# Heads of two selective scans written out, and the second of them run in 1024-wide units in place

## What was changed

- `antialiased` copies the selector matrices during its last loop, and the block `selectors` is gone.
- `scan2`: the first group's projections are written out ahead of the loop. They go to separate PSUM banks (`early_dt` and `early_b` in the second input bank, C in the output bank), VectorE does the elementwise work of the first group that GpSimd did, and one early state spread uses the `early_dt` bank. The clearing of `fore` and `aft` is cut to the columns that stay zero. The last unit is summed and multiplied on VectorE in place of an accumulating DMA and GpSimd.
- `scan3`: rewritten in 128 units of 1024 columns (one unit is one whole sequence for one block of states), without a carry. The feed is made in place in PSUM, the product with C in place in `state` (a ring of 4 units). The spreads use 64 rows, those of the input of one unit issued alternately with those of the decay of the next. The Dp term is added by matmuls with `place`, and ScalarE copies the result out. The first two groups are written out, with their elementwise work on VectorE, and the last unit is multiplied on VectorE.
- The other groups of 512 columns keep their elementwise work on GpSimd, in slots of one unit each.

```diff
@@ -654,7 +659,7 @@
             skewed(pool, PAIRS, UN, PEEL, body)
-def antialiased(nc, consts, x, xt):
+def antialiased(nc, consts, x, xt, selr, ysel):
...
+                if j == 8:
+                    dve.wait_ge(scan_in, 16)
+                    dve.tensor_copy(selr[:, 0:8 * P], scan["sel"][:, 0:8 * P]).then_inc(copied, 1)
...
-def selectors(nc, consts, selr, ysel):
...
-            dve.tensor_copy(selr[:, 0:16 * P], c["sel"]).then_inc(copied, 1)
-            dve.tensor_copy(selr[:, 16 * P:], c["seln"]).then_inc(copied, 1)
-            dve.tensor_copy(ysel[:], c["ysel"]).then_inc(copied, 1)
+        early_dt, early_b = ps_u[1][:, 0:N], ps_u[1][:, N:2 * N]
...
+            pe.matmul(ps_m[:], c["wxp"][:, 0:P], xt[:, 0:N], start=True, stop=True).then_inc(xp_ps, 8)
+            pe.wait_ge(ready, 5)
+            pe.wait_ge(xp_done, 8)
+            pe.matmul(early_dt, wdt[:], xp[:], start=True, stop=True).then_inc(dt_ps, 8)
+            pe.matmul(early_b, c["wb"], xp[:], start=True, stop=True).then_inc(b_ps, 8)
+            pe.matmul(ps_y[:], c["wc"], xp[:], start=True, stop=True).then_inc(c_ps, 8)
+            pe.wait_ge(hi_b, 8)
+            pe.matmul(early_b, negid[:], parts_b[:, 0, 0], start=False, stop=True,
+                      skip_group_check=True).then_inc(b_rest, 8)
...
+                    if isinstance(q, int) and q == 0 and i == 1:
+                        bank = early_dt
+                        pe.wait_ge(relu_done, 8)
...
+            act.wait_ge(xp_ps, 8)
+            act.activation(xp[:].rearrange("p (n t) -> p n t", t=TOK),
+                           ps_m[:].rearrange("p (t n) -> p n t", t=TOK), ACT.Copy).then_inc(xp_done, 8)
...
+            act.wait_ge(b_ps, 8)
+            act.activation(parts_b[:, 0, 0], early_b, ACT.Copy).then_inc(hi_b, 8)
+            act.wait_ge(b_rest, 8)
+            act.activation(parts_b[:, 0, 1], early_b, ACT.Copy).then_inc(lo_b, 8)
+            act.wait_ge(delta_done, 8)
+            act.activation(parts_d[:, 0, 0], delta[:], ACT.Copy).then_inc(hi_d, 8)
...
+                if isinstance(p, int) and p == UNITS - 1:
+                    dve.wait_ge(ahead_done, UNITS)
+                    dve.wait_ge(back_done, UNITS)
+                    dve.tensor_tensor(ahead[:, v % 4], ahead[:, v % 4], back[:, v % 4], ALU.add).then_inc(last_sum, 1)
...
+                    dve.wait_ge(y_part, UNITS - 2)
+                    dve.tensor_tensor(prod[:, 1], ahead[:, v % 4], cs[:, v % 8 // 2].rearrange("p i n -> p (i n)"),
+                                      ALU.mult).then_inc(last_done, 1)
+                if not (isinstance(s, int) and s < 8):
+                    return
+                if s == 4:
+                    dve.wait_ge(grown_done, 8)
+                    dve.tensor_tensor(ex[:], ex[:], one[:], ALU.subtract).then_inc(off_done, 8)
+                    dve.wait_ge(off_done, 8)
...
-            for t in (fore, aft):
-                pool.memset(t[:], 0.0).then_inc(zeroed, 1)
+            pool.memset(fore[:, :, :, 0:1], 0.0).then_inc(zeroed, 1)
+            pool.memset(aft[:, :, :, TOK - 1:TOK], 0.0).then_inc(zeroed, 1)
...
-        parts = m.sb("r_parts", [P, 2, 3, 2, N], F32R)
-        decay = m.sb("r_decay", [P, 2, Q4, N])
-        state, prod = m.sb("r_state", [P, 2, Q4, N]), m.sb("r_prod", [P, 2, Q4, N])
-        carry = m.sb("r_carry", [P, Q4, Q4])
-        bs, cs = m.sb("r_bs", [P, 2, Q4, N]), m.sb("r_cs", [P, 2, Q4, N])
...
+        delta, du, ex, one, ln = (m.sb("r_" + t, [P, N]) for t in ("delta", "du", "ex", "one", "ln"))
+        parts_d, parts_u, parts_bc = (m.sb("r_parts" + t, [P, 2, 2, 2 * N], F32R) for t in ("d", "u", "bc"))
+        decay, state = (m.sb("r_" + t, [P, 4, 2 * N]) for t in ("decay", "state"))
+        bs, cs = (m.sb("r_" + t, [P, 2, 2, 2 * N]) for t in ("bs", "cs"))
+        ps_d, ps_u = m.banks("r_pd", 1, (P, 2 * N))[0], m.banks("r_pu", 2, (P, 2 * N))
+        ps_m, ps_y = (m.banks("r_p" + t, 1)[0] for t in "my")
...
+        LAG_B, LAG_E, LAG_D, LAG_A, LAG_P, LAG_Y, LAG_V = 12, 16, 17, 18, 19, 20, 21
+        EARLY = 16
+        early = (ps_m[:], ps_y[:]), (ps_u[1][:, 0:N], ps_u[1][:, N:2 * N])
...
+                p, e = s - LAG_D, s - LAG_E
+                if live(p, UNITS):
+                    half, _, q, g = cells(u - LAG_D)
+                    if (u - LAG_D) % 16 == 0:
+                        pe.wait_ge(lo_u, p + 16)
+                    wait(pe, scanned, p - 1)
+                    jobs.append((ps_u[(u - LAG_D) % 2], parts_u[:, half], q, g, u_rep))
+                if live(e, UNITS):
+                    half, _, q, g = cells(u - LAG_E)
+                    if (u - LAG_E) % 16 == 0:
+                        pe.wait_ge(lo_d, e + 16)
+                    wait(pe, decayed, e)
+                    jobs.append((ps_d, parts_d[:, half], q, g, d_ps))
+                for chunk in range(2):
+                    for part in range(2):
+                        for bank, parts, q, g, done in jobs:
+                            rows, at = slice(q // 2 * 64, q // 2 * 64 + 64), slice(chunk * N, (chunk + 1) * N)
+                            mm = pe.matmul(bank[:, at], selr[rows, (4 * q + g) * P:(4 * q + g + 1) * P],
+                                           parts[rows, part, at], start=(part == 0), stop=(part == 1),
+                                           tile_position=(q // 2 * 64, 0))
+                            if chunk == 1 and part == 1:
+                                mm.then_inc(done, 1)
...
+                o, z = s - LAG_Y, (u - LAG_Y) % UNROLL3
+                if z % 2 == 1 and live(o, UNITS):
+                    _, phase, _, g = cells(z)
+                    if z % 8 == 1:
+                        wait(pe, y_done, o - 1)
+                    if z % 8 == 3:
+                        for chunk in range(2):
+                            pe.matmul(ps_y[:], place[:, 2 * phase + chunk],
+                                      xc[:, columns(o - z % 16 + 8 * chunk, N)], start=False, stop=False,
+                                      skip_group_check=True)
...
+                        pe.wait_ge(multiplied, o + 1)
+                    for chunk in range(2):
+                        for q in (phase, phase + 2):
+                            quad = q ^ chunk
+                            mm = pe.matmul(ps_y[quad * 32:(quad + 1) * 32], ysel[:, g * 32:(g + 1) * 32],
+                                           state[:, (z - 1 + q // 2) % 4, chunk * N:(chunk + 1) * N], start=(g == 0),
+                                           stop=(g == 3), tile_position=(0, quad * 32), skip_group_check=True)
+                    mm.then_inc(y_part, 2)
...
+                    act.wait_ge(d_ps, e + 1)
+                    wait(act, scanned, e - 3)
+                    act.activation(decay[:, v % 4], ps_d[:], ACT.Exp, scale=aneg[:, g:g + 1]).then_inc(decayed, 1)
...
+                p, v = s - LAG_A, u - LAG_A
+                if live(p, UNITS):
+                    _, phase, q, _ = cells(v)
+                    dve.wait_ge(u_rep, p + 1)
+                    if v % 8 < 2:
+                        dve.wait_ge(s_copied, p + 2 + v % 8)
+                    feed = ps_u[v % 2]
+                    dve.tensor_tensor(feed[:], feed[:], bs[:, phase, q // 2], ALU.mult).then_inc(fed, 1)
+                    dve.wait_ge(fed, p + 1)
+                    dve.wait_ge(decayed, p + 1)
+                    wait(dve, y_part, p - 3)
+                    dve.tensor_tensor_scan(state[:, v % 4], decay[:, v % 4], feed[:], 0.0, ALU.mult,
+                                           ALU.add).then_inc(scanned, 1)
+                if isinstance(p, int) and p == UNITS - 1:
+                    dve.wait_ge(scanned, UNITS)
+                    dve.tensor_tensor(state[:, v % 4], state[:, v % 4], cs[:, phase, q // 2], ALU.mult).then_inc(last_done, 1)
+                    dve.wait_ge(y_part, UNITS)
...
+                p, v = s - LAG_P, u - LAG_P
+                if live(p, UNITS - 1):
+                    _, phase, q, _ = cells(v)
+                    pool.wait_ge(scanned, p + 1)
+                    if v % 8 < 2:
+                        pool.wait_ge(s_copied, p + 6 + v % 8)
+                    pool.tensor_tensor(state[:, v % 4], state[:, v % 4], cs[:, phase, q // 2],
+                                       ALU.mult).then_inc(multiplied, 1)
......
```

More of the change, by code:

```diff
@@ L665, in antialiased @@
         c, const_in = consts["fir"]
+        scan, scan_in = consts["scan"]
         bands = c["up"], c["down"]
@@ L956, in body @@
                            parts_u[:, half]).then_inc(u_rep, 1)
+                if live(p, UNITS) and not (isinstance(s, int) and s == 8):
+                    inputs()
                 if k in (3, 4) and live(s, UNITS):
@@ L1062, in states @@
                             wait(act, fed, q - 2)
-                        act.activation((bs, cs)[second][:, buf, i], ps_m[:],
+                        bank = early_dt if isinstance(q, int) and q == 0 and i == 1 else ps_m[:]
```

(69 more changed lines are left out.)

498 lines of the change are left out of this document (263 added, 235 removed).

## The program it belongs to

```python
def mamba_fwd(x, in_w, conv_w, conv_b, xproj_w, dt_w, dt_b, A_log, Dp, out_w):
    ...
    dbl = xc @ xproj_w.T
    dtr = dbl[..., :dr]
    Bs = dbl[..., dr:dr + ds]
    Cs = dbl[..., dr + ds:]
    dt = jax.nn.softplus(dtr @ dt_w.T + dt_b)
    A = -jnp.exp(A_log)

    def step(h, inp):
        dt_t, B_t, C_t, x_t = inp
        dA = jnp.exp(dt_t[..., None] * A)
        h = dA * h + (dt_t * x_t)[..., None] * B_t[:, None, :]
        y = jnp.einsum('bds,bs->bd', h, C_t)
        return (h, y)
    ...
    y = ys.transpose(1, 0, 2) + xc * Dp
```

## The kernel as it stood

| what | us |
|---|---|
| median of three runs | 1993.02 (1990.98 to 1994.20) |
| the profiled execution's own time | 1983.95 |
| span of the profiled execution | 1982.0 |
| VectorE busy | 1571.7 (79%) |
| TensorE busy | 1586.5 (80%) |
| ScalarE busy | 1162.7 (59%) |
| GpSimd busy | 1170.3 (59%) |

### Its profile

One profiled execution on the slowest core, in us unless ns is written; L12 is line 12 of the kernel. 1 busy time (PEld: TensorE's weight loads), 2 busy tenths in 40 slices (PEclk: granted clock), 3 DMA queues, 4 the chain that ended last, 5 costly groups with the idle time before them and its releaser, 6 DMA issues. The chain is left out here.

```text
span 1982.0 us, 30935 instructions
## 1 busy us (share of the span) xinstructions
PE 1586.5 (80%) x9878; PEld 871.7 (44%) x9878; DVE 1571.7 (79%) x1549; ACT 1162.7 (59%) x1889; POOL 1170.3 (59%) x881
## 2 busy tenths in 40 slices
PE   5888877997678788887878885577888888888687
PEld 2555534885233333333333332154555545555333
DVE  3788745545699999999999998341999999999854
ACT  3444475334666667767676664465656566665356
POOL 0666601000477777777777776003999999999701
PEclk8999988998899999999999998786999999999898
DMA  4000000000254554455454554000000000000001
GB/s 137 2 0 0 1 0 1 1 1 1 43 98 94 95 95 90 90 95 95 85 97 94 95 96 94 20 1 0 1 0 0 0 0 0 0 0 0 12 1 43
DMA packets 23435, 78.21 MB, mean 39 GB/s; under 512 B 3792, under 2 KB 4816, under 8 KB 23120
## 3 DMA queue, kind: packets, MB, share of 16 engines
q0 software_dynamic: 18432, 67.12, 17.9%
q1 hardware_dynamic: 4944, 10.35, 1.8%
HBM read 8.25 MB, written 2.10 MB: 5 GB/s over the span
## 5 line engine op out<-in xcount | busy, mean ns | idle before, releaser
L1178 POOL TENSOR_TENSOR s_prod<-s_ahead,s_cs 128x1024 f32<-128x1024 f32 x128 | 310.6, 2427 | 186.3 <-DVE s_back L1155 151.5
L1713 POOL TENSOR_TENSOR r_prod<-r_state,r_cs 128x512 f32<-128x512 f32 x256 | 323.4, 1301 | 16.4 <-DVE r_state L1654 15.3
L1152 DVE TENSOR_TENSOR_SCAN s_ahead<-s_fore,s_pu 128x1024 f32<-128x1024 f32 x128 | 292.7, 2287 | 8.8 <-ACT s_fore L1074 1.8
L1155 DVE TENSOR_TENSOR_SCAN s_back<-s_aft,s_pu 128x1024 f32<-128x1024 f32 x128 | 289.4, 2261 | 0.0
L1641 DVE TENSOR_TENSOR r_feed<-r_pu,r_bs 128x512 f32<-128x512 f32 x256 | 164.4, 686 | 64.6 <-PE r_pu L1483 64.4
L1074 ACT ACTIVATE s_fore<-s_pd,s_aneg 128x896 f32<-128x896 f32 x128 | 129.9, 1015 | 112.0 <-PE s_pd L942 110.9
L1606 ACT ACTIVATE r_decay<-r_pd,r_aneg 128x512 f32<-128x512 f32 x256 | 168.3, 686 | 23.9 <-PE r_pd L1483 23.5
L1145 DVE TENSOR_TENSOR s_pu<-s_pu,s_bs 128x1024 f32<-128x1024 f32 x128 | 154.5, 1207 | 23.0 <-PE s_pu L942 23.0
L1483 PE MATMUL r_pu<-r_parts,selr 128*128 128x512 f32 x512 | 162.5, 440 | 7.6 <-DVE r_feed L1641 7.5
L942 PE MATMUL s_pu<-s_partsu,selr 64*128 64x512 f32 x512 | 98.6, 463 | 78.8 <-DVE s_back L1155 75.4
L1654 DVE TENSOR_TENSOR_SCAN r_state<-r_decay,r_carry,r_feed 128x512 f32<-128x512 f32 x128 | 156.2, 1261 | 0.0
(11 more groups left out here) (255 smaller groups left out, 3350.0 us busy)
## 6 DMA issues: line engine op xcount, KB each, us to landing
s_ahead<-s_back POOLq DMA_DIRECT2D x128, 512.0 KB, 4.5
x_act<-in_x_dram SPq DMA_DIRECT2D x8, 256.0 KB, 5.6
out_dram<-x_act SPq DMA_DIRECT2D x16, 128.0 KB, 2.3
k_scan<-in_pack_scan_dram SPq DMA_DIRECT2D x1, 1600.0 KB, 10.7
k_fir<-in_pack_fir_dram SPq DMA_DIRECT2D x1, 1600.0 KB, 14.1
k_l<-in_pack_l_dram SPq DMA_DIRECT2D x1, 450.0 KB, 7.1
k_ln<-in_pack_ln_dram SPq DMA_DIRECT2D x3, 131.0 KB, 2.8
k_mlp<-in_pack_mlp_dram SPq DMA_DIRECT2D x2, 194.0 KB, 5.1
```

What stands on the lines that cost most here:

```text
L1152: dve.tensor_tensor_scan(ahead[:, v % 4], f, feed[:], 0.0, ALU.mult, ALU.add).then_inc(ahead_done, 1)
L1155: dve.tensor_tensor_scan(back[:, v % 4, ::-1], a[:, ::-1], feed[:, ::-1], 0.0, ALU.mult, ALU.add).then_inc(back_done, 1)
L1178: pool.tensor_tensor(prod[:, b], ahead[:, v % 4], cs[:, buf].rearrange("p i n -> p (i n)"), ALU.mult).then_inc(prod_done, 1)
L1713: pool.tensor_tensor(prod[:, v % 2, q], state[:, v % 2, q], cs[:, v % UNROLL // 4, q], ALU.mult).then_inc(multiplied, 1)
```

## Measured

New time over old: 0.9711, so faster.

| | before | after |
|---|---|---|
| median | 1992.0 us (1988.41 to 1994.2, 4 runs) | 1933.14 us (1929.56 to 1940.93, 4 runs) |
| profiled execution's own time | 1983.95 us | 1930.74 us |
| its span | 1982.0 us | 1928.6 us |

The ratio is 0.9711, with a 95% interval of 0.9684 to 0.9738: faster by 59 us in the medians, by 53.4 us in the spans of the two profiled executions. The ledger goes by the spans, from landmark to landmark.

The account below looks back on a forecast made before the run. The prediction took VectorE to bound both scans, except at their heads and in the third scan's stalls on TensorE. Gains of 34 + 10 + 9 + 3 + 3 = 59 us gave 1934 us, with 1914 to 1962 holding 8 times in 10.

Parts of the forecast that it names:

- its own work sets a floor of 442 us: Third scan's loop: 128 units, each a feed and a scan on VectorE at 3.45 us, make 442 us.
- The 32 us of stalls in the loop before: Third scan's loop before: some 32 us of VectorE's idle time, beyond the head, are stalls on TensorE's input spreads.
- 17 us of new stalls: Third scan's new loop: 17 us allowed for GpSimd's bursts that the four-deep state ring may not hide, off 51 at most.
- The heads, 10 and 9 us: Starts of the scans: first feed about 10 us sooner in the third scan, about 9 in the second.
- 3 for the selectors: Selectors block and its boundary: dropping them saves 3 us, since the FIR stage has idle VectorE time.
- The ends, 3 and 0 us: Last units: the second scan's saves about 3 us without an accumulating DMA; the third's ends as late as before.
- the loop's term: Third scan's loop: a gain of 34 us, left from 51 at most after 17 us of new stalls.
- The strongest way to the other side: Third scan: engines hold the same ring, 4.2 us a unit, loop 538 us, kernel 2013 us; any slowdown over 0.2% had 0.04.

## Afterwards

### Why the prediction was right, and where one of its steps was not

The main cause of the measured 59 us is the third scan's loop, 28 of the 53.4 us between the two traces: its time fell from 493.45 to 465.4 us, because GpSimd, which was busy 469.9 of the 493.45 us and stalled the others, has 66 us less to do, and because TensorE's spreads on half the rows keep pace with the new form. Some 5 of the 28 us are the granted clock, an estimate: it fell to half for 3.4 us in five of the 13 groups from the 2nd to the 14th in the trace before (twice in one) and in none of them after. At full clock a group of 8 units took 30.6 to 31.0 us before and 29.0 to 29.3 after. Two runs show what it rests on. With the spreads of the changed kernel on all 128 rows of TensorE, so that they cannot run two at a time, the loop took 524.9 us and the kernel 1993.37 us: without the spreads on half the rows the rest of the change makes the loop 31 us longer than before. And in the kernel before, with GpSimd's low part of B and C put first and three of its operations narrowed, the loop took 464.4 us with TensorE's work unchanged, and a group 29.0 to 29.3 us; with the low part put first alone a group still took 30.5 to 31.0 us. What stalled the loop before was GpSimd's load. No run gave the changed kernel GpSimd's old load back, so that its lighter load is what lets the new loop run is read from the traces.

- **VectorE bounds the scans and its own work sets a floor of 442 us: right.** It was busy 439.7 us in the loop of the changed kernel and 459.9 before. The 20 us between them are the combination with y (10.9 us), the scans with a carry (128, each 0.06 us dearer: 8 us) and shorter operations' overheads.
- **The 32 us of stalls in the loop before are TensorE's, and the half-row spreads remove them by unloading it: the step that failed.** The wait stood at TensorE's spreads, but TensorE itself waited 43.0 us for GpSimd's low part of B and C. Putting that part first took the wait away (2.9 us) and the stalls stayed, as TensorE then waited for GpSimd's products (28.9 us) instead: it was GpSimd's load as a whole. The change takes 66 us off it: the low part (17.8 us) goes to a matmul and ScalarE, a step of softplus (21.0 us) to ScalarE, the wider products save 22 us, and the elementwise work of one group fewer falls into the loop. Without these stalls the old loop took 464.4 us, no more than the new one. The half-row spreads did unload TensorE, from 421.4 to 365.3 us busy, but they are needed for another reason: with all rows in use the eight spreads of a unit of the 1024-wide form start one by one, and a group takes 32.4 to 33.6 us. That they are issued in pairs makes no difference: issued four and four, groups at full clock took 29.1 us.
- **17 us of new stalls, from GpSimd's bursts: mis-sized, and from elsewhere.** VectorE is idle 25.7 us in the loop. Its waits are for y (17.4 us) and for spreads. TensorE waited only 0.7 us for GpSimd's products, but 19.6 us for ScalarE's low part of B and C, 13.8 for its copies of C and 11.3 for its copies of y. With three of four copies of y taken away the loop took 482 us, as the clock fell in most groups, and the groups without a fall took 29.0 us, no less than with all copies: of these the copies are not the cause; the others were read in the trace and not tested. So the loop brought 28 us, not 34, and only some 23 at equal clock, an estimate from the groups.
- **The heads, 10 and 9 us, and 3 for the selectors: right in size.** The third scan's first feed came 8.6 us sooner in its block. For the second, block and head together brought 14.7 us, less 1.8 that went back in its units, 12.9 against the forecast 12. Part of that is the clock, which the forecast left out: the second scan's first two projections took 1.10 us each, where they had taken 2.04 and 2.05. The selectors in their own block again cost 2.95 us in one run, 2.3 of it the block.
- **The ends, 3 and 0 us: right**, with 3.7 and -0.5.
- **The sum.** 59 us were forecast and 59 measured in the medians, but 53.4 in the spans. By the spans the loop's term was 6 us too large, and that is nearly all the difference; the medians hide it, as the profiled execution before was 8 us faster than its median and that after only 2.4. That the median came within 1 us of the forecast is luck: the single runs of the changed kernel spread over 11 us, and the loop's term rested on the wrong engine.
- **The strongest way to the other side**, units at 4.2 us, did not come about. The spreads on all rows came near it, with 4.1 us a unit (524.9 / 128), and it was TensorE, itself waiting 34.0 us for ScalarE's decays, and not GpSimd, that held the ring.

### What to carry to other kernels

When one engine waits for a second, look at what the second waited for before naming it: here VectorE waited for TensorE, and TensorE for an operation behind four products in GpSimd's queue. An engine busy 95% of a loop makes stalls wherever its results are due, and reordering its work only moves them (a group of the old loop took 30.5 to 31.0 us either way) where taking 48 us of work from it removes them (29.0 to 29.3). Compare such runs at equal clock: the reordered loop was 8 us shorter, and most of that was the clock. Before a loop is bound anew, count every engine's work in the new form: here VectorE's stalls could be removed in the new form only because half-row matmuls ran two at a time.

### What the hardware showed unexpectedly

- Matmuls on different halves of TensorE's rows ran at once even when four of one half stood ahead of four of the other in its program: their starts are 0.01 us apart. The order of issue within such a set of eight made no difference to their time (1.14 us against 1.13), where eight on all rows took 1.98 us (1499.91 to 1501.89).
- The granted clock fell to half for about 3.4 us once in nearly every group of 8 units in two variants of the changed kernel, in three groups of a third whose loop is that of the changed kernel, and in the changed kernel's own trace only at the loop's start and end. When it met y's matmuls (1.84 us for 1.06) or those of the Dp term (2.77 for 1.88), VectorE waited 1.4 to 1.9 us, 11 and 10 times, and the loop took 484 and 482 us instead of 465. One of the two variants had less work than the changed kernel. TensorE had been idle 1.4 us ahead of the fall, but it is so in the changed kernel too, where the clock stayed up. With more work on TensorE (the spreads on all rows) the clock was full throughout.
